# Blocks of four heads instead of two in a token-wide attention, with one matrix kept in DRAM

## The diff under test

A block now holds the four heads of a set: scores of 128 x 1536 packed over three PSUM banks (heads 1 and 2 straddle a bank's end, so their score matmul is cut in two), and `e`, `e_hi` and `e_lo` 1536 wide, with two buffers for `e_lo` instead of three. The sums of two heads share a bank: one head's weights are 49 columns wide, the other's 98, of which the first 49 are zeros (GpSimd sets them), and the low half of `e` is multiplied with all 49 columns instead of 25. The sums are taken out by two copies per set instead of four, and are transposed two heads at a time. To make room, the second batch's score matrix `raw1` is stored to DRAM at the start, and 15 DMAs bring it back into `mm_lo` after the first output tile; the splitting starts one group of tiles later. The four `ca` columns of it are kept in `ca1`.

```diff
-PAIRS = SETS * TILES * R // 2
-EW = 2 * CAD
-BUFS = 3
+QUADS = SETS * TILES
+EW = R * CAD
+E_BUFS, HI_BUFS, LO_BUFS = 3, 3, 2
...
-        raw1 = sb("raw1", [P, KT * SETS, R, P])
...
-        ybuf = sb("ybuf", [P, TILES, NH, YC], F32R)
+        ybuf = sb("ybuf", [P, TILES, 3 * NH // 2, YC], F32R)
...
+        def y_of(i, h):
+
+            m = h // 2
+            rows = ybuf[:, i].rearrange("p k d -> p (k d)")
+            return rows[:, (3 * m + 2) * YC:(3 * m + 3) * YC] if h % 2 else rows[:, 3 * m * YC:(3 * m + 2) * YC]
+
+        def y_cols(h):
+            return YC if h % 2 else 2 * YC
...
+        def sT_bank(p):
+            return 3 * (p % 2)
...
# SP
+            for j in range(KT):
+                sp.wait_ge(raw1_made, 4 * (j + 1))
+                sp.dma_start(raw_kept[:, j * NH:(j + 1) * NH, :], raw1[:, 2 * j:2 * j + 2].rearrange("p n r k -> p (n r) k")).then_inc(raw_out, 16)
...
+                    if i == 0 and b + 1 < B:
+                        sp.wait_ge(raw_out, KT * 16)
+                        sp.wait_ge(nT_ps, CT * (b + 1))
+                        for j in range(KT):
+                            for k, (h0, h1) in enumerate(((6, 8), (0, 3), (3, 6))):
+                                sp.dma_start(mm_heads(mm_lo, j, k).bitcast(F32), raw_kept[:, j * NH + h0:j * NH + h1, 0:NK]).then_inc(raw_in, 16)
...
# GpSimd
+            z_rows = ybuf[:, :, :, :].rearrange("p i (m t) d -> p i m t d", t=3)
+            nc.gpsimd.memset(z_rows[:, :, :, 0, :].bitcast(F32), 0.0).then_inc(z_made, 1)
...
# ScalarE
+                def quad_exps(p):
+                    N = b * QUADS + p
                     act.wait_ge(sT_ps, N + 1)
+                    if p >= E_BUFS:
+                        act.wait_ge(elo_made, N - E_BUFS + 1)
+                    nc.scalar.activation(e_of(p), flat(sT_bank(p), 3), ACT.Exp, scale=SCALE).then_inc(e_made, 1)
                     if p % 2 == 0:
+                        if p >= HI_BUFS:
+                            act.wait_ge(pv_done, N - HI_BUFS + 1)
+                        nc.scalar.activation(e_hi[:, p % HI_BUFS, :], flat(sT_bank(p), 3), ACT.Exp, scale=SCALE).then_inc(eha_made, 1)
...
-                        for n in range(2 * g, min(2 * g + 2, 3 * KT)):
+                        if g == 1:
+                            act.wait_ge(raw_in, 3 * KT * 16)
+                        for n in range(max(0, 2 * g - 2), 3 * KT if g + 1 == GROUPS else 2 * g):
                             next_high(n)
...
# VectorE
+                for p in range(QUADS):
+                    N = b * QUADS + p
                     if p % 2:
                         dve.wait_ge(e_made, N + 1)
+                        if p >= HI_BUFS:
+                            dve.wait_ge(pv_done, N - HI_BUFS + 1)
+                        nc.vector.tensor_copy(e_hi[:, p % HI_BUFS, :], e_of(p)).then_inc(ehd_made, 1)
+                        dve.wait_ge(ehd_made, b * QUADS // 2 + p // 2 + 1)
                     else:
+                        dve.wait_ge(eha_made, b * QUADS // 2 + p // 2 + 1)
+                    if p >= LO_BUFS:
+                        dve.wait_ge(pv_done, N - LO_BUFS + 1)
+                    nc.vector.tensor_tensor(e_lo[:, p % LO_BUFS, :], e_of(p), e_hi[:, p % HI_BUFS, :].bitcast(F32), ALU.subtract)\
                         .then_inc(elo_made, 1)
+                    if p == QUADS // 2:
+                        take(0)
+                take(1)
...
# TensorE, scores
+                    for r in range(R):
...
+                        at = r * CAD
+                        while at < (r + 1) * CAD:
+                            to = min((r + 1) * CAD, (at // BANK + 1) * BANK)
+                            last = mul(flat(sT_bank(p), 3)[:, at:to], gT[:, s, kt * P:(kt + 1) * P], aTs[:, s, r, at - r * CAD:to - r * CAD],
+                                       start=True, stop=True, skip_group_check=True)
+                            at = to
...
# TensorE, sums
+                    for r in range(R):
+                        if kt == 0 and s == 1 and r == 0:
+                            pe.wait_ge(nsa_made, SETS * b + 1)
+                        if kt == 0 and s == 1 and r == 2:
+                            pe.wait_ge(nsd_made, SETS * b + 1)
+                        mul(PS[0:y_cols(r), 6 + r // 2, 0:CAD], y_of(kt, s * R + r), e_hi[:, p % HI_BUFS, r * CAD:(r + 1) * CAD],
+                            start=(kt == 0 and r % 2 == 0), stop=False, skip_group_check=True)
                     pe.wait_ge(elo_made, N + 1)
+                    for r in range(R):
+                        last = mul(PS[0:y_cols(r), 6 + r // 2, 0:CAD], y_of(kt, s * R + r), e_lo[:, p % LO_BUFS, r * CAD:(r + 1) * CAD],
+                                   start=False, stop=(kt == TILES - 1 and r % 2 == 1), skip_group_check=True)
```

More of the change, by code:

```diff
@@ L134, in build @@
         vs_lo = sb("vs_lo", [P, strip_w], F32R)
-        with (nc.sbuf_tensor("e_hi", [P, BUFS, EW], F32R) as e_hi, nc.sbuf_tensor("ns1", [P, R, CAD], F32) as ns1,
-              nc.sbuf_tensor("vcab", [NH * NT, H], F32) as vcab, nc.sbuf_tensor("p2T", [NH * NT, G2], F32) as p2T):
+        with nc.sbuf_tensor("e_hi", [P, HI_BUFS, EW], F32R) as e_hi, nc.sbuf_tensor("vcab", [NH * NT, H], F32) as vcab:
             pass
         mm_hi = sb("mm_hi", [P, MMW], F32R)
-        with nc.sbuf_tensor("e_lo", [P, BUFS, EW], F32R) as e_lo:
+        with (nc.sbuf_tensor("e_lo", [P, LO_BUFS, EW], F32R) as e_lo, nc.sbuf_tensor("e2nd", [P, EW], F32) as e2nd,
+              nc.sbuf_tensor("ns0", [P, 2, CAD], F32) as ns0):
             pass
         mm_lo = sb("mm_lo", [P, MMW], F32R)
-        raw1 = sb("raw1", [P, KT * SETS, R, P])
         xin = sb("xin", [P, 2, H])
@@ L152, in build @@
         ca0 = sb("ca0", [P, KT * SETS * R, NT])
+        ca1 = sb("ca1", [P, KT * SETS * R, NT])
         wd = sb("wd", [P, KT * NH, NT - 1])
@@ L169, in build @@
             pass
-        with nc.sbuf_tensor("ns0", [P, R, CAD], F32) as ns0:
+        with (nc.sbuf_tensor("ns1", [P, 2, CAD], F32) as ns1, nc.sbuf_tensor("p2T", [NH * NT, G2], F32) as p2T,
+              nc.sbuf_tensor("e01", [P, 2, EW], F32) as e01):
             pass
         aTm = sb("aTm", [P, R, CAD], F32R)
-        with nc.sbuf_tensor("e", [P, BUFS, EW], F32) as e:
-            pass
         with (nc.sbuf_tensor("xT_used", [P, H], F32), nc.sbuf_tensor("tmp", [P, YW, NH, 2], F32) as tmp,
@@ L180, in build @@
         xT_lo = sb("xT_lo", [P, 2, KT, P], F32R)
[L182 to L185, removed]
+        with nc.sbuf_tensor("wqT", [P, NH, H], F32) as wqT:
+            with nc.sbuf_tensor("raw1", [P, KT * SETS, R, P], F32) as raw1:
+                pass
+            with (nc.sbuf_tensor("wk_in", [P, 2, CT, H], F32) as wk_in,
+                  nc.sbuf_tensor("wq_in", [P, KT, H], F32) as wq_in, nc.sbuf_tensor("wqca_in", [NT, H], F32) as wqca_in,
+                  nc.sbuf_tensor("v_ca", [B * NT, H], F32) as v_ca):
+                pass
         with (nc.sbuf_tensor("pT_hi", [P, NH, G2], F32R) as pT_hi, nc.sbuf_tensor("pT_lo", [P, NH, G2], F32R) as pT_lo,
@@ L220, in y_to, with e_of @@
             at = lo * (YW + 1)
-            return ybuf[:, i].rearrange("p (a q) d -> p a q d", a=2)[:, :, 2 * (k - 1):2 * k, at:at + YW]
+            return ybuf[:, i].rearrange("p (a q t) d -> p q a t d", a=2, t=3)[:, k - 1, :, 1:3, at:at + YW]
+        def y_of(i, h):
[4 more added lines that the diff above has]
+            return YC if h % 2 else 2 * YC
+        def e_of(p):
+            return e2nd[:, :] if p % E_BUFS == 2 else e01[:, p % E_BUFS, :]
+        def sT_bank(p):
+            return 3 * (p % 2)
         def mm_two(half, j, h):
@@ L270, in ns_of @@
             return (ns0, ns1)[s]
+        raw_kept = nc.dram_tensor("raw_kept", (P, KT * NH, P), F32, kind="Internal").ap()
         ex_kept = nc.dram_tensor("ex_kept", (B, TILES, P, NH * P), F32, kind="Internal").ap()
@@ L298, in build @@
                                                                 sem("elo_made"), sem("pv_done"))
+        acc_done = sem("acc_done")
         nsa_made, nsd_made, nT_ps, rl_made, tmp_made, s2_made = (sem("nsa_made"), sem("nsd_made"), sem("nT_ps"), sem("rl_made"),
@@ L303, in build @@
         p2x_ps, p2x_made, px_made = sem("p2x_ps"), sem("p2x_made"), sem("px_made")
+        raw_out, raw_in, ca1_made, z_made = sem("raw_out"), sem("raw_in"), sem("ca1_made"), sem("z_made")
         vcab_zero, vcab_in, p2T_made = sem("vcab_zero"), sem("vcab_in"), sem("p2T_made")
@@ L362, in _ @@
                 load_ex(2)
-                sp.wait_ge(pv_done, (b + 1) * PAIRS)
+                sp.wait_ge(pv_done, (b + 1) * QUADS)
                 sp.dma_start(bias[:, :], bout.partition_broadcast(P)).then_inc(bias_in, 16)
@@ L424, in y_columns @@
             def y_columns(b):
-                ca = ca0[:, :, :] if b == 0 else raw1[:, :, :, NK:P].rearrange("p n r t -> p (n r) t")
+                ca = ca0[:, :, :] if b == 0 else ca1[:, :, :]
```

(141 more changed lines are left out.)

10 lines of the change are left out of this document (removed).

## The program it belongs to

```python
query = x @ Wq;  keyt = enc @ Wk;  valt = enc @ Wv
hs = _mha(query, keyt, valt)                       # 2048 queries, 124 keys
ca_q1 = einsum('btc,th->bch', ca, Wq_ca)           # 384 rows
ca_q1 = ca_q1[:, linspace(0, 383, 2048).astype(int64), :]
ca_hs1 = _mha(ca_q1, x, x)                         # 384 distinct queries, 2048 keys
ca_hs2 = _mha(ca_hs1 @ Wq, ca @ Wk_ca, ca @ Wv_ca) # 4 keys
out = (hs + ca_hs2) @ Wout + b_out + x
```

## The kernel as it stood

| | |
|---|---|
| median of 3 runs | 831.53 us (830.09 to 836.07) |
| the profiled execution's own time | 830.17 us |
| its span in the trace | 828.4 us |
| PE busy (matmuls) | 781.5 us, 94% |
| DVE busy | 523.1 us, 63% |
| ACT busy | 384.4 us, 46% |
| POOL busy | 167.3 us, 20% |
| chain that ended last | PE 80%, DVE 9%, ACT 5%, issue 4%, DMA 1% |

### Its profile

One profiled execution on the slowest core, in us unless ns is written; L12 is line 12 of the kernel. 1 busy time (PEld: TensorE's weight loads), 2 busy tenths in 40 slices (PEclk: granted clock), 3 DMA queues, 4 the chain that ended last, 5 costly groups with the idle time before them and its releaser, 6 DMA issues.

```text
span 828.4 us, 13270 instructions
## 1 busy us (share of the span) xinstructions
PE 781.5 (94%) x5025; PEld 698.7 (84%) x5025; DVE 523.1 (63%) x975; ACT 384.4 (46%) x1042; POOL 167.3 (20%) x229
## 2 busy tenths in 40 slices
PE   6998999999798989999997999999979899999998
PEld 5878999999665669999996999999946557999997
DVE  2346776667799995444433766776689997534432
ACT  1534444444588872233222444444468895212321
POOL 7024722111200001242220411112110000121221
PEclk9999999999899999999999999999979999999999
DMA  8003222223210012344522222222320001434432
GB/s 321 1 22 118 83 83 83 84 88 106 81 52 1 1 52 99 134 153 148 169 66 80 83 85 83 83 83 83 108 94 1 0 1 68 141 115 172 146 115 96
DMA packets 27382, 74.17 MB, mean 90 GB/s; under 512 B 2860, under 2 KB 4396, under 8 KB 27320
## 3 DMA queue, kind: packets, MB, share of 16 engines
q1 hardware_dynamic: 27320, 73.33, 25.7%
HBM read 46.02 MB, written 27.26 MB: 88 GB/s over the span
## 4 chain that ended last, share of the span: by engine, by line
PE 80%; DVE 9%; ACT 5%; issue 4%; DMA 1%; SPq 0%
PE PS L1017 29%; PE PS L1211 17%; PE PS L1195 8%; PE PS L992 5%; DVE e_lo L822 4%; PE PS L1114 4%; PE PS L1144 3%; ACT e_hi L592 3%; PE PS L957 2%; PE PS L970 2%; DVE e_hi L816 2%; PE PS L935 2%; PE PS L1110 1%; PE PS L1091 1%; PE PS L1177 1%
## 5 line engine op out<-in xcount | busy, mean ns | idle before, releaser
L1017 PE MATMUL PS<-mm_hi,xT_hi 128*128 128x280 f32 (+3 forms) x480 | 162.1, 338 | 1.7 <-DVE xT_lo L693 1.7
L734 DVE TENSOR_REDUCE mpart<-PS 128x4 f32<-128x512 f32 x192 | 131.8, 688 | 48.5 <-PE PS L992 48.5
L1017 PE MATMUL PS<-mm_lo,xT_hi 128*128 128x280 f32 (+3 forms) x480 | 157.5, 328 | 0.0
L1017 PE MATMUL PS<-mm_hi,xT_lo 128*128 128x280 f32 (+3 forms) x480 | 157.0, 327 | 0.0
L822 DVE TENSOR_TENSOR e_lo<-e,e_hi 128x768 fp32r<-128x768 f32 x128 | 122.6, 977 | 9.8 <-ACT e_hi L592 7.6
L588 ACT ACTIVATE e<-PS 128x768 f32<-128x768 f32 x128 | 104.4, 816 | 19.8 <-PE PS L1091 16.4
L456 POOL TENSOR_TENSOR ex<-ex,rinv 128x992 f32<-128x992 f32 x32 | 59.1, 1847 | 252.8 <-DVE rinv L728 252.8
L1017 PEld LDWEIGHTS PS<-mm_hi,xT_hi 128*128 128x128 f32 x480 | 90.5, 188 | 2.6 <-issue 2.5
L1017 PEld LDWEIGHTS PS<-mm_hi,xT_lo 128*128 128x128 f32 x480 | 90.6, 189 | 0.3
L544 ACT ACTIVATE ex<-PS,neg 128x124 f32<-128x124 f32 x256 | 89.9, 365 | 2.1 <-DVE neg L701 2.1
L1017 PEld LDWEIGHTS PS<-mm_lo,xT_hi 128*128 128x128 f32 x480 | 90.3, 188 | 0.2
(11 more groups left out here) (139 smaller groups left out, 1334.3 us busy)
## 6 DMA issues: line engine op xcount, KB each, us to landing
xin<-in_x SPq DMA_DIRECT2D x64, 320.0 KB, 3.4
ex_kept<-ex SPq DMA_DIRECT2D x32, 512.0 KB, 2.9
ex<-ex_kept SPq DMA_DIRECT2D x32, 512.0 KB, 3.5
out<-res SPq DMA_DIRECT2D x32, 320.0 KB, 2.4
wq_in<-in_L_xattn_Wq SPq DMA_DIRECT2D x2, 800.0 KB, 10.0
wo_in<-in_L_xattn_Wout SPq DMA_DIRECT2D x1, 1600.0 KB, 7.4
wk_in<-in_L_xattn_Wk SPq DMA_DIRECT2D x1, 960.0 KB, 5.4
wk_in<-in_L_xattn_Wk_ca SPq DMA_DIRECT2D x1, 960.0 KB, 7.4
```

The source lines that it names most:

```text
L734: nc.vector.tensor_reduce(mpart[:, n // 2, :, 2 * (n % 2):2 * (n % 2) + 2, i].rearrange("p s k -> p k s"), PS[:, 6 + N % 2, :].rearrange(" ...
L1017: last = mul(PS[:, slot(T, k), p0:p0 + w], l[:, i % 2, j, :], rr[:, m0:m0 + w], start=(j == 0 and n == 0), stop=(n == 2), skip_group_check ...
```

## Timing with the edit

The kernel now needs 1.6% less time.

The changed kernel took 818.75 us (median of 4 runs, 817.97 to 821.56) where the kernel before took 830.99 beside it; the ratio is 0.984, with a 95% interval of 0.981 to 0.987. The prediction was 822 us, with a range of 812 to 832.

The account below looks back on a forecast made before the run. VectorE limits, ScalarE closely behind. At best 17 us saved, less about a third for ring (3 us) and filling (3 us), leaves 11; less 2 outside the attention, net about 9: 822 us, range 812 to 832.

Parts of the forecast that it names:

- VectorE as the limit: In the attention: two new blocks cost VectorE 4.39 us where four old ones cost 4.94, at best 17 us saved.
- The ring as a cost: In the attention: a coarser ring with two score buffers exposes PE's hand-over after e_lo longer, perhaps 0.1 us a group (3 us).
- should still fit: In the attention: PE, with 28 matmuls where it had 24, should still fit; no time was taken off for it.
- Filling the ring: At the start of each batch's attention: filling costs some 1.6 us more per batch (3 us).
- The DRAM trip: Outside the attention: at most 40 us of DMA queue, mostly hidden; 2 us lost, with zeroing and waits at the start.
- the way to a slower kernel: First batch's output stage: reloads delay probabilities' loads, PE stalls 15 to 20 us, ending near 841 us; slower by over 1%: 0.11.

## Review

### Why the prediction was right, and for which reasons

The time, 818.75 us against 822 forecast, fell in the range, and the place was right: the gain lies in the attention over all tokens, whose two stages became 13.5 us shorter, because two blocks of four heads take 4.59 us where four blocks of two took 5.02. (Such a group is the same work in both kernels; there are 32 of them, and the time for one is called the period.) The reason given was only partly right. Two errors in the sum offset each other, so that the forecast came within 4 us is in part luck.

**VectorE as the limit, at 0.55 us saved per group.** The forecast added durations: 4.94 us of VectorE for four blocks before, 4.39 for two after, 17 us over 32 groups at best. But instructions that follow one another without a wait overlap by some 0.09 us on VectorE, so its own pace was 4.67 us before and not 4.94, as a run of the kernel before showed in which the score matmuls were moved ahead and VectorE, in the steady groups, waited for nothing. That a steady group did take 4.94 us before is a coincidence: VectorE's waits for ScalarE made up the difference. Counted by starts, VectorE's work falls from 4.67 to 4.34 us, which is 0.33 and not 0.55. And width is only part of that: with all of VectorE's and ScalarE's instructions in the changed kernel cut back to 768 elements, the period rose by 0.16 us (4.59 to 4.75), 5 us over 32 groups, and the kernel took 820.7 us, still 1.6% less than the kernel before. For what it was meant to price, the wider instructions, the term was about three times too large.

**The ring as a cost.** The engines go round a ring: TensorE's scores, ScalarE's exponentials, VectorE's low halves `e_lo`, and TensorE's low-half matmuls, behind which the next scores stand. The forecast took 0.1 us per group off because a coarser ring would expose TensorE's hand-over longer. The sign was wrong: TensorE's recorded waits for `e_lo` fell from 50.7 to 8.1 us. With the scores moved ahead of the wait for `e_lo`, and nothing else changed, the old kernel's period fell by 0.275 us (5.020 to 4.745), and it took 821.3 us, 1.6% less than the kernel before. The same move in the changed kernel takes off 0.124 us (4.587 to 4.463). In the steady groups alone, without the switch between the two sets, the moves take off 0.28 and 0.16 us. So the ring still costs something with four heads to a block, but some 0.11 us a group less: a gain of 3 to 4 us over 32 groups where the forecast had a loss of 3.

**The main cause.** Half as many blocks: hand-overs and waits that a block pays once are paid half as often. Wider instructions are the smaller part, since of the 0.433 us per group 0.27 stays when they are cut back to the old width. The 0.433 us can be laid out so: 0.16 is width (the cuts), 0.11 the shortened ring (the difference of the two moves in the steady groups), and 0.05 the switch between the sets, which takes 4.92 us for 5.98, with two copies of the sums for four. The 0.11 left fits VectorE's wait between its copy and its own subtraction, which occurs once per group now and twice before: with the instructions cut back, a copy of 768 elements holds up the next copy, which doesn't depend on it, for 0.47 us, and the subtraction, which does, for 0.59. The last two parts were read from traces and not tried alone, and the parts overlap, since what limits in the end changed. What the shared sum banks, the wider weights and the two `e_lo` buffers for three cost or gave was not tried alone either.

**TensorE "should still fit".** It did so barely. With the scores moved ahead in the changed kernel, two blocks take about 4.4 us in which TensorE is never idle, while VectorE's unhindered starts (1.68 + 0.99 + 1.68 us) come to 4.34: TensorE is then the limit. In the changed kernel as it stands, cutting the scores at the banks (three matmuls of 512 columns a block instead of six pieces) brought the period from 4.587 to 4.525: the straddling heads cost the change some 2 us.

**Filling the ring, 3 us.** From the first score matmul to the first low-half matmul it took 5.0 and 5.3 us before and 7.7 and 6.8 after, 4 us more in all, part of it, in both kernels, at half clock. The size was right. It is given back: from VectorE's first subtraction on, the first two groups took 23.7 us over both batches before and 19.3 after, and from the last group's first subtraction to the end it is 1.2 us less, so the stages gained 13.5 of the period's 13.9 us.

**The DRAM trip, 2 us, and as the way to a slower kernel.** No cost of it shows. The forecast bounded 5,120 small pieces at 40 us from the mean time of a packet, while most packets are larger (22,986 of 27,382 before are of 2 KB or more). The trace of the changed kernel shows the 15 reloads issued within 8 us, each landed 3 to 4.2 us later, and the first use 13 us after the last issue:

```profile
L402 SPq DMA_DIRECT2D mm_lo<-raw_kept x15: 359/479/602, 322.6 to 330.3; - x15
L675 ACT ACTIVATE mm_hi<-mm_lo x15: 398/505/508, 343.1 to 428.9; 128x372 fp32r<-128x372 f32 x10, 128x248 fp32r<-128x248 f32 x5
...
DMA to landing us min/median/max: 3.0/3.9/4.2
```

The first batch's output stage, from the first transposition of the sums to the end of its last output matmul, took 132.9 us before and 132.4 after. No instruction is recorded as waiting for the zeroing on GpSimd (2.7 and 1.4 us).

### What to carry to other kernels

When several engines hand blocks round and all are 90 to 95% busy, look in the timeline for an instruction that waits while the next block's first work stands behind it in the same queue. Here, moving that work ahead of the wait was worth 10.5 us in the attention where larger blocks were worth 13.5, and it showed how much of the time was ring and how much was work. Cost an engine by the distances between starts and not by durations: a duration contains a part that the next instruction hides unless it waits (0.09 us of 0.96 here). And when an instruction grows wider, count again the engine that gets the leftovers, here TensorE, whose matmuls were cut at bank ends.

### What was not expected of the hardware

VectorE's subtraction of 768 elements lasts 0.958 us and of 1536 elements 1.757, yet back to back it costs 0.87 and 1.68. The Trainium skill, on its page "VectorE: DVE Perf Modes", section "The TRN2 errata — SBUF-src ops pay a fixed extra latency per instruction", gives (N + 151) / 0.96 ns for one float32 `tensor_tensor`; the estimates by it, 957 and 1757 ns, agree with these durations. It also says that many small tiles pay the latency each time. Here that holds only in part: of the 0.157 us that 151 / 0.96 ns comes to, an estimated 0.07 (0.87 less 768 / 0.96 ns) was left for an instruction right behind another.

ScalarE's exponentials of 768 elements last 0.80 to 0.82 us and, where nothing holds them up, start 0.69 to 0.71 apart. The Trainium skill, "ScalarE: Activation LUTs", section "What ACT_TABLE_LOAD costs", has an overlap of about 93 ns for ACTIVATEs in a row; here it is 0.10 to 0.13 us.

The granted clock fell to 0.50, which is 1.2 GHz, at the start of an attention stage. In the changed kernel's first one, TensorE was busy for 2.17 of the 5 us in which it fell, as these windows show (the clock is the number behind POOL's):

```profile
220.00:225.00 5.00, 2.17 (x11) 1.74 (x10) 4.10 (x11) 1.50 (x8) 0.00 (x0) 0.82 0.16 58
225.00:230.00 5.00, 3.72 (x14) 2.95 (x12) 3.39 (x7) 3.47 (x5) 1.34 (x1) 0.50 0.00 0
```
